# First FFN matmul with W_1 stationary and the tokens moving, per-partition vectors, a later residual, and W_o in eight buffers

**Profile.** How to read it: one execution, slowest core, us unless ns; L and a number is a source line. 1 busy time by engine, 2 the same in 40 slices (tenths; PEclk the granted TensorE clock), 3 DMA queues, 4 the chain that set the end, 5 groups by cost and what they waited for, 6 DMA issues and landing times.

```text
span 3955.3 us, 51478 instructions; the slowest of 8 cores (3933.9 to 3955.3 us)
## 1 busy us (share of the span) xinstructions
PE 3565.6 (90%) x17812; PEld 1675.2 (42%) x17812; DVE 1711.7 (43%) x2335; ACT 1646.4 (42%) x2190; POOL 584.2 (15%) x854
## 2 busy tenths in 40 slices
PE   5899988999978999788667999999999999999999
PEld 2444433444444444333223444444444444444444
DVE  5566624555550002235544263452635436263450
ACT  4345523436654556455221533425244351533520
POOL 1233320013322210000000011010111101011010
PEclk9999998999989999899888999999999999999999
DMA  9999899969989999888987585675857668586564
GB/s 246 262 285 292 270 231 299 327 205 298 307 269 293 302 281 279 258 266 249 260 227 217 164 261 182 223 243 178 262 176 240 205 201 259 171 256 187 185 200 160
DMA packets 285535, 956.77 MB, mean 242 GB/s; under 512 B 32608, under 2 KB 49248, under 8 KB 278112
## 3 DMA queue, kind: packets, MB, share of 16 engines
q1 hardware_dynamic: 169248, 537.66, 42.1%
q0 software_dynamic: 83488, 303.08, 27.9%
q10 hardware_dynamic: 32544, 112.74, 9.4%
HBM read 871.56 MB, written 115.34 MB: 250 GB/s over the span
## 4 chain that ended last, share of the span: by engine, by line
PE 55%; DMA 25%; issue 6%; DVE 6%; ACT 5%; POOL 1%; SPq 1%; DVEq 0%; ACTq 0%; POOLq 0%
PE F L846 19%; PE Y L881 16%; PE KP L686 8%; DMA TR<-tr_in 7%; DMA WS<-w_in 5%; PE Y L733 4%; PE AT L774 3%; PE AT L827 3%; DMA XR<-x_in 2%; DMA y<-BA 2%; PE Y L862 2%; DMA U<-xn_scr 2%; DMA W<-w2q_scr 2%; PE TQ L751 1%; DMA xn_scr<-XN 1%
## 5 line engine op out<-in xcount | busy, mean ns | idle before, releaser
L881 PE MATMUL Y<-W,Q2T 128*128 128x512 fp8e4 x4096 | 890.5, 380 | 13.6 <-DMA W<-w2q_scr 11.7
L846 PE MATMUL F<-W1B,XQF 128*128 128x512 fp8e4 x3584 | 800.8, 384 | 27.7 <-DMA W1B<-w1q_scr 20.5
L686 PE MATMUL KP<-XT,WKQ 128*128 128x512 bf16 x3072 | 684.4, 385 | 37.5 <-DVE RT2b L1056 21.4
L881 PEld LDWEIGHTS Y<-W,Q2T 128*128 128x128 bf16 x4096 | 400.9, 98 | 500.0 <-issue 21.7
L846 PEld LDWEIGHTS F<-W1B,XQF 128*128 128x128 bf16 x3584 | 352.3, 99 | 450.9 <-issue 52.5
L686 PEld LDWEIGHTS KP<-XT,WKQ 128*128 128x128 bf16 x3072 | 302.4, 99 | 404.6 <-issue 60.5
L1086 DVE SCALAR_TENSOR_TENSOR H<-F,DQ,B 128x512 f32<-128x512 f32 x256 | 191.9, 751 | 545.7 <-PE F L846 545.6
L1217 ACT ACTIVATE WS<-WS 128x1024 f32<-128x1024 f32 x256 | 270.2, 1057 | 268.2 <-DMA WS<-w_in 262.4
L1228 ACT ACTIVATE O<-WS,nmag 128x1024 fp8e4<-128x1024 f32 x256 | 287.3, 1144 | 192.5 <-DVE WS L957 126.3
L1116 DVE SCALAR_TENSOR_TENSOR H<-H,HS,GB 128x1024 f32<-128x1024 f32 x256 | 311.9, 1277 | 72.7 <-DMA GB<-g_in 60.4
L1294 ACT ACTIVATE JK<-H 128x1024 bf16<-128x1024 f32 x128 | 135.3, 1057 | 468.5 <-DVE H L1116 462.4
(11 more groups left out here) (115 smaller groups left out, 2989.9 us busy)
## 6 DMA issues: line engine op xcount, KB each, us to landing
W<-w2q_scr SPq DMA_DIRECT2D x256, 512.0 KB, 5.2
WS<-w_in POOLq DMA_DIRECT2D x226, 512.0 KB, 10.2
W1B<-w1q_scr SPq DMA_DIRECT2D x224, 512.0 KB, 4.0
WS<-w_in ACTq DMA_DIRECT2D x172, 512.0 KB, 9.3
WS<-w_in SPq DMA_DIRECT2D x114, 512.0 KB, 8.7
TR<-tr_in SPq DMA_DIRECT2D x96, 512.0 KB, 14.5
XA<-x_in SPq DMA_DIRECT2D x32, 1024.0 KB, 17.9
B<-b_in POOLq DMA_DIRECT2D x128, 256.0 KB, 3.9
```

What stands on the lines that cost most here:

```text
L686: i = pe.matmul(self.KP[n % 3][:, h * 512:(h + 1) * 512], self.WKQ[j][:, d * 256 + h * 128:d * 256 + h * 128 + 128], xt[..., d * 128:(d + ...
L846: m = pe.matmul(self.FP[i % 2], self.XQF[i % 2][:, dd * 128:(dd + 1) * 128], self.w1buf(k)[:, d * 512:(d + 1) * 512], start=dd == 0, stop= ...
L881: m = pe.matmul(self.YP[n % 4], self.Q2T[g % 2][:, oc * 256 + t * 128:oc * 256 + t * 128 + 128], self.W2[k % 4][:, o * 512:(o + 1) * 512], ...
```

**Timings so far.**

| | before |
|---|---|
| time, median of 3 runs | 3971.49 us (3970.04 to 4173.11) |
| profiled execution: time, span | 3956.89 us, 3955.3 us |
| PE busy | 3565.6 us (90%), 17812 matmuls |
| DVE busy | 1711.7 us (43%) |
| ACT busy | 1646.4 us (42%) |
| POOL busy | 584.2 us (15%) |
| DMA moved | 956.77 MB, mean 242 GB/s |

**Reference program.**

```python
def act_quant(x):      # per token, 8 bits
    scale = 127.0 / jnp.clip(jnp.max(jnp.abs(x), axis=-1, keepdims=True), 1e-05)
    q = jnp.clip(jnp.round(x * scale), -128.0, 127.0) / scale
    return x + jax.lax.stop_gradient(q - x)
def bitlinear158(x, w, b):
    xq = act_quant(rms_norm(x))
    wq = weight_quant(w)            # -1, 0, 1 times mean |w|
    return jnp.einsum('bsd,od->bso', xq, wq) + b
def _L0_ffn_ref(x, w1, b1, ln_g, ln_b, w2, b2):
    h = jax.nn.silu(bitlinear158(x, w1, b1))
    h = jax.nn.gelu(h, approximate=False)
    h = layer_norm(h, ln_g, ln_b)   # over the inner width, 8192
    return bitlinear158(h, w2, b2)
...
x = x + attention(xn) + ffn(xn)     # xn = layernorm(x), attention ends with @ W_o
```

**Change tried.**

- `F`: W_1's 128 x 128 pieces are stationary and 256 tokens move. H has the inner index on the partitions and both token tiles side by side. Two PSUM tiles of 1024 columns take turns.
- b1, g and be are loaded once as `VEC` (128 x 192) and used as bias and scale of ScalarE, one activation for each 256 columns.
- Sums and maxima over the inner width are taken over the free axis on VectorE, for the squares with additions on GpSimd, and then over the partitions by products with ones (`pe_stats`); the maxima are first turned by a product with the identity.
- The transposes of H to Q2T, their evictions and the chunk loads of b1, g and be are gone. The dequantising factors go along the free axis (`DQT`, `MU`).
- `O` adds only b2; x is added to the base before the second product's result (`pre`). W_o's pieces use eight buffers instead of six, b2 moves. Four of the 128 pieces of each rounded weight stay in SBUF between the two passes (`KEPT`), and the rates of the background work change. W_q's loads are spread over 16 steps.

```diff
-    def pe_ffn1(self, pe, k):
+    def pe_ffn1(self, pe, n):
         s = self.s
...
+        g, c = n // 16, n % 16
+        xq = self.XQF.rearrange("p (t d c) -> p t d c", t=2, d=16)
+        if c == 0:
+            for t in range(2):
+                pe.wait_ge(s[f"xqf{t}"], 16 * (g + 1))
+            pe.wait_ge(s["dve_dqt"], 3 * g + 3)
+        if n >= 2:
+            pe.wait_ge(s["dve_h"], n - 1)
...
+        for o in range(4):
+            for z in range(2):
+                k = 2 * n + z
+                if o == 0:
+                    pe.wait_ge(s[f"w1_{k % 4}"], 16 * (k // 4 + 1))
+                for d in range(8):
+                    m = pe.matmul(self.FQ[n % 2][:, o * 256:(o + 1) * 256],
+                                  self.w1buf(k)[:, d * 512 + o * 128:d * 512 + (o + 1) * 128],
+                                  xq[:, :, 8 * z + d, :], start=z == 0 and d == 0, stop=z == 1 and d == 7)
+        m.then_inc(s["pe_f"], 1)
+
+    def pe_stats(self, pe, k, g):
+        s = self.s
+        if k == "stats":
+            pe.wait_ge(s["dve_h"], 16 * g + 16)
+            pe.wait_ge(s["dve_s2"], 2 * g + 1)
+            pe.matmul(self.FQ[0][:, 0:512], self.onesf, self.SUMS, start=True, stop=True).then_inc(s["pe_st"], 1)
+        elif k == "scale":
+            pe.wait_ge(s["dve_m"], 15 * g + 15)
+            pe.wait_ge(s["dve_s2"], 2 * g + 2)
+            for t in range(2):
+                pe.matmul(self.FQ[1][:, t:t + 1], self.SUMS[:, 256 + t * 128:384 + t * 128], self.onesf[:, 0:1],
+                          start=True, stop=True)
+            for t in range(2):
+                m = pe.matmul(self.FQ[0][:, t * 128:(t + 1) * 128], self.AM[:, t * 128:(t + 1) * 128], self.identf,
+                              start=True, stop=True)
+            m.then_inc(s["pe_st"], 1)
+            pe.wait_ge(s["dve_sc"], 15 * g + 14)
+            pe.matmul(self.FQ[0][:, 512:768], self.onesf, self.AM, start=True, stop=True).then_inc(s["pe_st"], 1)
+        else:
+            pe.wait_ge(s["dve_dqt"], 3 * g + 2)
+            pe.matmul(self.FQ[1][:, 512:768], self.onesf, self.AM, start=True, stop=True).then_inc(s["pe_st"], 1)
```

VectorE's part of the norm (`dve_norm`), and ScalarE's and GpSimd's:

```diff
+        elif k == "norm":
+            parts = [self.H[:, c * 1024:(c + 1) * 1024].rearrange("p (o t) -> p o t", t=256)
+                     for c in (2 * q, 2 * q + 1)]
+            for v in parts:
+                ve.tensor_tensor(v, v, self.MU.unsqueeze(1).to_broadcast([128, 4, 256]), ALU.subtract
+                                 ).then_inc(s["dve_n"], 1)
...
+                ve.tensor_tensor(v, v, self.RSTD.unsqueeze(1).to_broadcast([128, 4, 256]), ALU.mult
+                                 ).then_inc(s["dve_n"], 1)
...
+            ve.tensor_reduce(self.TMP if q else self.AM, tokens(self.H[:, q * 2048:(q + 1) * 2048]), axis=AX.X,
+                             op=ALU.max, apply_absolute_value=True).then_inc(s["dve_m"], 1)
...
+                for o in range(16 * q, 16 * q + 16):
+                    h = self.H[:, o * 256:(o + 1) * 256]
+                    i = ac.activation(h, h, AF.Silu, bias=self.VEC[:, o:o + 1])
...
+        ac.activation(self.square(m), self.H[:, c * 1024:(c + 1) * 1024], AF.Square).then_inc(s["act_sq"], 1)
...
+        po.tensor_tensor(self.ACC, self.ACC, self.square(m), ALU.add).then_inc(s["pool_acc"], 1)
```

The plan of pass2 and of the second product (one `yield` is one step of the loop that places the work between the matmuls):

```diff
     def pass2(self, g):
+        self.put("sums", g, 3)
         self.put("stats", g)
         yield
...
+        for j in range(8):
+            self.put("norm", g, j)
+            if j:
+                self.put("most", g, j - 1)
             yield
             yield
+        self.put("most", g, 7)
         self.put("scale", g)
+        if g < 7:
+            self.put("dqt", g + 1)
         yield "normed"
         self.put("quant", g, 0)
-        self.put("quant", g, 1)
         yield "ready"
...
     def ffn2(self, g, fill):
...
-                if at != "ready" or (g == 6 and 8 * e + rz > 26):
-                    at = next(fill, None)
...
+                if at != "ready" and 8 * e + rz > 2:
+                    at = next(fill, "ready")
```

The W_o product:

```diff
-                ve.tensor_tensor(self.BS[n % 3], self.YP[n % 4], self.XR[n % 3], ALU.add
-                                 ).then_inc(s["dve_o"], 1)
...
-                ve.tensor_tensor(self.BS[n % 3], self.BS[n % 3], self.B2, ALU.add).then_inc(s["dve_o"], 1)
+                ve.tensor_tensor(self.BS[n % 3], self.YP[n % 4], self.B2, ALU.add).then_inc(s["dve_o"], 1)
...
+                ve.tensor_tensor(self.BA[n % 2], self.BA[n % 2], self.XR[n % 2], ALU.add).then_inc(s["dve_pre"], 1)
```

More of the change, by code:

```diff
@@ L19 @@
 NEGBIG = -1.0e9
+KEPT = 124
 EPS = 1e-5
@@ L80, in refill @@
     def refill(self):
-        while self.spare and self.loaded < len(self.units):
-            n, (b, free, gate) = self.loaded, self.spare.pop(0)
+        while self.loaded < len(self.units):
+            n = self.loaded
+            if self.units[n][0] == "q" and self.units[n][2] >= KEPT:
+                self.ld[n] = self.ld[n - 128 + KEPT]
+                self.loaded += 1
+                continue
+            if not self.spare:
+                return
+            b, free, gate = self.spare.pop(0)
             self.loaded += 1
@@ L209, in kq @@
                 self.put("xo", XO_AT[n])
+            first = self.pair_of[7, 0]
+            if first <= n < first + 16 and (n - first) % 2 == 0:
+                self.put("wq", (n - first) // 2)
             self.put("rope", n)
@@ L244, in fetch @@
         kind, e, q = self.u_order[-1]
-        if kind == "o" and slot > 5:
+        if kind == "o" and slot > 5 and not late:
             self.left[slot] = (name, value)
@@ L349, in ffn @@
             put("w1", k)
+        put("vectors")
         put("dq")
+        put("dqt", 0)
         assert not bg.o8_gone and not bg.gone
+        assert ("mean", 1) in self.steps
         for i in range(2):
             put("xq", i)
-        for n in range(2):
-            put("b1", n)
         def ticks(rate):
@@ L360, in ticks @@
                 yield
-        self.nq = 0
         self.ffn1(0, ticks(0.75))
[L364 to L367, removed]
+        for z in (6, 7):
+            self.fetch(z, "pe_f", 16, True)
         bg.eng = "act"
@@ L419, in ffn1 @@
             n = 16 * g + c
[L420 to L427, removed]
+            self.put("F", n)
+            for k in (2 * n + 4, 2 * n + 5):
+                if k < 32 or 36 <= k < 256:
+                    self.put("w1", k)
+            next(fill, None)
+            next(fill, None)
+            if c in (6, 10, 14):
+                self.put("sums", g, c // 4 - 1 if c < 14 else 2)
             if c % 4 == 3:
@@ L435, in pass2 @@
     def pass2(self, g):
+        self.put("sums", g, 3)
         self.put("stats", g)
         yield
[L438 to L446, removed]
+        for j in range(8):
+            self.put("norm", g, j)
+            if j:
+                self.put("most", g, j - 1)
             yield
             yield
+        self.put("most", g, 7)
         self.put("scale", g)
+        if g < 7:
+            self.put("dqt", g + 1)
         yield "normed"
         self.put("quant", g, 0)
-        self.put("quant", g, 1)
         yield "ready"
[L454 to L457, removed]
+        for j in range(1, 8):
+            self.put("quant", g, j)
             yield
-            if g < 7:
-                yield
+            yield
+            yield
     def ffn2(self, g, fill):
@@ L466, in ffn2 @@
                 k = 32 * g + 8 * e + rz
+                last = [8 * g + 2 * e + t - 2 for t in range(2)]
                 self.put("Y", k)
+                if rz == 4:
+                    for n in last:
+                        self.put("pre", n + 2)
                 if rz == 7:
[L469 to L473, removed]
+                    for n in last:
+                        self.put("yo", n + 2)
                 if k + 4 < 256:
                     self.put("w2", k + 4)
-                if at != "ready" or (g == 6 and 8 * e + rz > 26):
-                    at = next(fill, None)
-                    if g == 6 and at is None:
-                        at = "ready" if 8 * e + rz > 18 else None
+                for n in last:
+                    if rz == 0 and n >= 0:
+                        self.put("yst", n)
+                    if rz == 2 and n >= 0:
+                        self.put("ba", n + 2)
+                if at != "ready" and 8 * e + rz > 2:
+                    at = next(fill, "ready")
+        if g == 7:
+            for n in (62, 63):
+                self.put("yst", n)
 class Kernel:
     def __init__(self):
-        self.nc = bass.Bass("TRN2", target_bir_lowering=False)
+        self.nc = bass.Bass("TRN2", target_bir_lowering=False, dynamic_dma_scratch_size=8 * KB)
         self.plan = Plan()
@@ L649, in w1buf, with squares, square @@
         return (self.W1A if k < 32 else self.W1B)[k % 4]
[L651 to L657, removed]
+    @staticmethod
+    def squares(m):
+        return m // 16 * 15 + m % 16
```

(58 more changed lines are left out.)

475 lines of the change are left out of this document (229 added, 246 removed).

**Effect.** The edit cost 11.5% of the run time.

The changed kernel took 4428.43 us (median of 5 runs, 4406.51 to 4482.96), the kernel before 3971.49 us (median of 5 runs, 3966.53 to 4216.02). The ratio is 1.1146 (95% interval 1.1107 to 1.1185): 11.5% slower, some 450 us.

What follows compares the result with a forecast made beforehand. TensorE was taken as the limit in the kernel's last half: 3971 - 130 - 50 + 20 + 15 + 200 (standing) = 4026 us, called 4000 as standing may overlap present waits; 8 times in 10 between 3870 and 4100.

Steps and rivals of the forecast that it cites:

- the length of VectorE's norm chain: Second product, before the scale: eight norm steps of 7.6 us, about 67 us with outputs, coming some 12 us late.
- The statistics: Second product, after its fourth step (14 us): sums need about 26 us, so TensorE stands 12 us.
- The transposes gone: First product: 128 transposes and their evictions removed, 16.3 us for each of 8 pairs, 130 us less.
- Twice as many matmuls of half the columns: On TensorE: 256-column matmuls at 120 ns against 217 for 512 columns, 20 us more over all.
- The fp32 products with ones: On TensorE: the added fp32 products for sums over partitions, 15 us more.
- W_o in eight places: Eight places for W_o take away most of TensorE's 62.3 us of waiting for it: 50 us less.
- The other side of the forecast: Both products with ones find sums ready; standing some 5 us a pair, kernel about 3860 us; over 2% faster: 0.23.

**Why the prediction was wrong.**

The forecast was 4000 us with a range of 3870 to 4100; the kernel took 4428. That TensorE would stand in the second product for sums from VectorE was right; how long, was not. The central estimate was only 0.7% above the kernel before, and a change within 2% was held likelier (0.44) than a kernel slower by over 2% (0.33).

**Main cause.** In every pair of tiles TensorE stands in the middle of the second product until VectorE has the sums over the inner width: 17.3 us for the statistics, 45.6 for the maxima and the scale, 3.6 in the short chain behind. On core 1 these waits add up to 333.4 + 143.0 + 20.5 + 9.0 = 506 us over the 8 pairs, against a span that grew by 441 us, some 28 of it by a lower granted clock at the end of that core. Two runs show that it is this standing. With GpSimd's additions of squares cut from 1024 columns to one, the standing fell by 28.5 us a pair and the kernel was 4.7% slower than before instead of 11.5%, some 268 us faster. With that, contiguous reductions, the scale's product moved 11 steps back, and the y stores and base loads moved back in SyncE's queue, it took 4009 and 4024 us beside 3962 to 3967 of the kernel before.

Moving the scale's product alone did less. Placed 11 steps later it found its sums (2.8 us of standing), but the kernel still took 4284 to 4288 us: TensorE then stood 21 to 24 us a pair for W_2, whose loads were in one DMA queue with a store of y that waited 25.2 us for VectorE.

**The step that failed: the length of VectorE's norm chain.** The prediction said that eight steps of 7.6 us would take 67 us with the outputs and come 12 us late, for 29 us of standing in a pair and 200 us in all. The mechanism was right and this term was mis-sized: a step takes 11.2 us on average (8.5 to 13.1), the chain about 99 with the outputs, and the standing is 66.5 us. Before the scale's product TensorE stood 45.6 us instead of the 12 forecast. Three things, which the sum left out, make up about these 34 us in the pair read: 18 from GpSimd beside the subtractions and multiplications (55.9 us for the 32 instead of 37.7), 11 from the reductions (29.5 instead of 18.1), and 4 from GpSimd beside the additions of x:

- The additions on GpSimd slow VectorE's operations with two SBUF inputs: 4.5 us for two instead of 2.35. The price (1224 ns) came from operations with one input in PSUM, which kept that time although GpSimd worked in the same stage. Without the additions the subtraction and the multiplication both took 1219 ns, the priced value, and the kernel was some 268 us faster. This is the larger half of the loss; a small part of it, 5 us of the 28 a pair, is at the statistics, where the additions' own time went too.
- The reduction was priced at 2.26 us from a row of contiguous columns. With columns 1 KB apart it takes 3.68. With contiguous reductions the kernel took 4273 us in its one run, and a pair 284 us instead of 300.
- The addition of x to the base, which stood in the W_o product before, moved into the same stretch of VectorE and suffered from GpSimd too: 1191 ns, and 688 without the additions.

**The statistics.** Predicted 12 us of standing, measured 17.3. The estimate of GpSimd's addition (2 x 1.27 us) was good: 9.8 us for the four. So was the 26 us of the chain: from the last chunk of H in SBUF (2267.6 us) to the sums (2293.5) it took 25.9. What was missed is its start. VectorE took that chunk out of PSUM only 5.2 us after the second product had begun (2262.3), as it was in a reduction of 3.7 us when the first product ended. These are the 5 us.

**The transposes gone.** Predicted 16.3 us for each of 8 pairs, 130 in all. Only half of it came. The 16.3 came from one first product of 128.7 us, the longest of six that took 125.8 on average; they take 114.2 now, 11.6 less each, with 1.4 to 1.7 us of a new wait. The second pair's gained 20 us (150.6 to 130.7). The first pair's lost 26 (138.3 to 164.0), as TensorE waited 43.2 us for W_1 in it instead of 18.6. That is some 64 us over all. With GpSimd's additions cut to one column the first pair's took 145 us; how they reach the loads of W_1 is open.

**Twice as many matmuls of half the columns.** Predicted 20 us more. 1024 of them were busy for 112.1 us, 109 ns each, half of the 217 ns for 512 columns at the same granted clock of 1.00, with a load of weights of 98 ns each hidden behind. It cost nothing. The row of 120 ns came from a stage where the 512 columns were slower as well (236.2 / 1024 = 231 ns).

**The fp32 products with ones.** Predicted 15 us over all. They hold TensorE for some 6 us in a pair, about 50 us in all, partly because they run right after a wait: the granted clock was 0.50 in the 7.8 us of the scale, which is the lower of the two levels (1.2 GHz), and 1.00 in the first product. With the scale's product 11 steps later and only 2.8 us of standing before it, its first two groups took 0.58 and 0.69 us instead of 0.99 and 1.20. The second product's own matmuls took 3 us a pair more, in the lower clock behind each standing.

**W_o in eight places.** Predicted 50 us less. The waits for W_o (62.3 us) did go, but the new standing took their place in the same stage: 27.0 us for the statistics and 21.1 us for the scale. The stage is 10.5 us shorter. The sum had put the standing at seven pairs; it is in all eight.

**The other side of the forecast,** that both sums would be ready and the kernel take 3860 us, was not reached even with GpSimd's additions cut to one column, the scale late, the reductions contiguous and the queue cleared: 6.2 us at the statistics and 7 to 9 us before the scale remained, and the kernel took 4009 us.

What stays open: how the remaining 13 us a pair of that last kernel (251.3 against 238.4) divide between its small waits and the fp32 products was not tried.

**What to carry to other kernels.**

When a reduction moves from the free axis to the partitions, its end becomes a product on TensorE, and TensorE waits for it in order: write down the whole chain before that product, from rows, and count the independent steps placed in front of it. Price each operation with the row of the same kind: where its inputs lie (SBUF or PSUM), how far apart its elements are, and what GpSimd does beside it. Before moving a late wait, look at what else hangs on the same chain: here a DMA queue with the next weights behind a store, and then a PSUM tile, took over a good part of the time. And take a stage's saving from the mean of all its passes, not from one: the one chosen here was the longest.

**What the runs showed of the hardware.**

- GpSimd's fp32 addition of 128 x 1024 (2.36 us alone, 2.67 on average) slows VectorE's operations with two inputs in SBUF: with the additions at 1024 columns instead of one, the mean rises from 1219 to 1974 ns (subtraction) and 1451 ns (multiplication), while a reduction keeps its 3.7 us.
- A reduction of 2048 fp32 columns to 256 outputs takes 2.28 us with neighbouring elements and 3.68 us with elements 1 KB apart.
- Matmuls of 256 columns, each with new weights of 128 columns, run at 109 ns each at a granted clock of 1.00. The Trainium skill, page "TensorE: Matmul & The Clock Gate", section "Step-by-step: what each phase is for", says that the next weights are loaded while the running matmul streams; the trace agrees, with loads busy for 100.1 us and matmuls for 112.0 in the same 113.7 us.
- VectorE's reciprocal of 256 columns took 1.75 us where other operations on 256 columns took 0.42.
